# Leaving out semaphore waits that other waits imply, on all engines of a fused decoder block

## The diff under test

A wait is left out at a line of the source when, at each place where that line runs, its condition already follows from other waits: a later signal of the same engine has been waited for, or the signalling step itself comes after it. The order of the steps, the signals, the buffers and the work stay as they were. Waits go on all engines: 49 lines on TensorE, 18 on VectorE, 26 on ScalarE, 12 on GpSimd and 4 on the DMA queue. Many of them act in the first turns alone. The core of the diff:

```diff
 # TensorE
             def a_A(r):
                 pe.wait_ge(on.a_qbd, upto(r))
-                if r > 0:
-                    pe.wait_ge(on.a_oT, upto(r - 1))
-                    pe.wait_ge(on.a_oTl, upto(r - 1))
...
             def a_wo(r):
-                pe.wait_ge(on.a_oT, upto(r))
                 pe.wait_ge(on.a_oTl, upto(r))
-                if r > 0:
-                    pe.wait_ge(on.x_prob, upto(r - 1, NU))
                 tokens_halves(X0, oT, wo).then_inc(on.a_wo_ps, 1)
...
             def x_s(r, u):
                 if u == 0:
-                    pe.wait_ge(on.x_q, upto(r))
                     pe.wait_ge(on.x_ql, upto(r))
                     pe.wait_ge(on.x_kbd, upto(r, QU + KC))
-                    pe.wait_ge(on.x_neg, upto(r))
...
             def f_gate(r):
-                pe.wait_ge(on.xnT["f"], upto(r))
                 pe.wait_ge(on.f_xnTl, upto(r))
-                if r > 0:
-                    pe.wait_ge(on.f_sT, upto(r - 1, TC))
-                    pe.wait_ge(on.f_sTl, upto(r - 1, TC))
...
             def f_u0(r):
-                pe.wait_ge(on.xnT["f"], upto(r))
-                pe.wait_ge(on.f_xnTl, upto(r))
                 f_up(0, F0, fwu).then_inc(on.f_u_ps, 1)
...
             def f_st(r, c):
                 pe.wait_ge(on.f_sw, upto(r, TC, c + 1))
-                pe.wait_ge(on.f_su, upto(r, TC, c + 1))
...
             def f_yy(r, c):
-                if r == 0:
-                    pe.wait_ge(w_hi, 14)
-                    pe.wait_ge(w_lo, 14)
-                pe.wait_ge(on.f_sT, upto(r, TC))
                 pe.wait_ge(on.f_sTl, upto(r, TC))
-                pe.wait_ge(on.f_s, upto(r, TC))
...
 # VectorE
             def norm_ve(s, r):
                 dve.wait_ge(on.mv[s], upto(r, 2))
-                if r > 0:
-                    dve.wait_ge(on.shift[s], upto(r - 1))
...
             def x_soft(r, u):
                 dve.wait_ge(on.x_s_ps, upto(r, NU, u + 1))
-                if u >= 2:
-                    dve.wait_ge(on.x_prob, upto(r, NU, u - 1))
-                elif r > 0:
-                    dve.wait_ge(on.x_prob, upto(r - 1, NU, NU - 1 + u))
...
             def x_on(r):
                 dve.wait_ge(on.x_av_ps, upto(r, 2))
                 dve.wait_ge(on.x_rT, upto(r))
-                if r > 0:
-                    dve.wait_ge(on.x_oT, upto(r - 1))
-                    dve.wait_ge(on.x_oTl, upto(r - 1))
...
 # ScalarE
             def x_prob(r, u):
                 act.wait_ge(on.x_max, upto(r, NU, u + 1))
-                if c == 1:
-                    act.wait_ge(on.x_pT_ps, upto(r, NU, last))
-                elif r > 0:
-                    act.wait_ge(on.x_pT_ps, upto(r - 1, NU, QU + last))
-                if c == 1:
-                    act.wait_ge(on.x_sum, upto(r, NU, u - QU + 1))
-                elif r > 0:
-                    act.wait_ge(on.x_sum, upto(r - 1, NU, u + QU + 1))
...
             def x_pt(r, u):
                 act.wait_ge(on.x_pT_ps, upto(r, NU, u + 1))
-                if r > 0:
-                    act.wait_ge(on.x_av_ps, upto(r - 1, 2, 1 + u % QU // 2))
-                elif u == 0:
+                if r == 0 and u == 0:
                     act.wait_ge(kv_out, KV_OUT * NG)
...
 # GpSimd
             def x_kbd(r, m):
-                if r == 0:
-                    pool.wait_ge(ld_v[0], landed(other_weights[0]))
                 pool.wait_ge(k_in[r % 2], loaded(r, 3))
-                if r > 0:
-                    pool.wait_ge(on.x_s_ps, upto(r - 1, NU))
```

More of the change, by code:

```diff
@@ L332, in x_load @@
             def x_load(r):
-                if r > 1:
-                    sp.wait_ge(on.x_neg, upto(r - 2))
                 sp.dma_start(keep[r % 2][:], row_of(a["mask"], r).rearrange("o u (c p) s -> p (o u c) s", p=P)
@@ L364, in g_store @@
                 if n % 2 == 0:
-                    sp.wait_ge(on.g_hi, 2 * (g + 1))
                     sp.wait_ge(on.g_lo, 2 * (g + 1))
@@ L378, in written @@
                 g = ((r + 1) * S2 - 1) // GW
-                if r == 0 or g > (r * S2 - 1) // GW:
-                    sp.wait_ge(kv_out, KV_OUT * (g + 1))
             def x_kin(r):
@@ L395, in x_vbd @@
                     sp.wait_ge(on.x_av_ps, upto(r - 2, 2))
-                else:
-                    sp.wait_ge(v_zero, 2)
                 dst = Vbd[r % 2]
@@ L461, in a_turn @@
                     pe.wait_ge(ld_w[0], landed(weights[0]))
-                if r > 0:
-                    pe.wait_ge(on.a_ktok, upto(r - 1))
                 pe.wait_ge(on.xn["a"], upto(r))
@@ L467, in a_qk @@
             def a_qk(r):
-                if r == 0:
-                    pe.wait_ge(w_hi, 1)
-                    pe.wait_ge(w_lo, 1)
-                pe.wait_ge(on.xnT["a"], upto(r))
                 pe.wait_ge(on.a_xnTl, upto(r))
@@ L479, in a_v @@
                 if r == 0:
-                    pe.wait_ge(w_hi, 2)
                     pe.wait_ge(w_lo, 2)
@@ L498, in a_s @@
                 if r == 0:
-                    pe.wait_ge(w_hi, 3)
                     pe.wait_ge(w_lo, 3)
@@ L504, in a_g @@
             def a_g(r):
-                if r == 0:
-                    pe.wait_ge(w_hi, 4)
-                    pe.wait_ge(w_lo, 4)
                 pe.wait_ge(on.a_Eraw, upto(r))
@@ L511, in a_c @@
             def a_c(r):
-                if r == 0:
-                    pe.wait_ge(w_ready, 4)
                 pe.wait_ge(on.a_gate, upto(r))
-                pe.wait_ge(on.a_Ehi, upto(r))
                 pe.wait_ge(on.a_Elo, upto(r))
@@ L526, in a_et @@
                 pe.wait_ge(on.a_rC, upto(r, TC))
-                pe.wait_ge(on.a_E, upto(r))
                 turn(E0, E[r % 2]).then_inc(on.a_ET_ps, 1)
@@ L540, in a_ktok @@
             def a_ktok(r):
-                pe.wait_ge(on.a_kr, upto(r))
                 pe.wait_ge(on.a_vtok, upto(r))
@@ L563, in a_state @@
                 pe.wait_ge(on.a_ktok, upto(r))
-                pe.wait_ge(on.a_vtok, upto(r))
                 pe.wait_ge(on.a_A, upto(r, TC, 1))
@@ L618, in a_wo @@
             def a_wo(r):
-                if r == 0:
-                    pe.wait_ge(w_hi, 5)
-                    pe.wait_ge(w_lo, 5)
-                pe.wait_ge(on.a_oT, upto(r))
                 pe.wait_ge(on.a_oTl, upto(r))
-                if r > 0:
-                    pe.wait_ge(on.x_prob, upto(r - 1, NU))
                 tokens_halves(X0, oT, wo).then_inc(on.a_wo_ps, 1)
@@ L641, in g_mm @@
                         pe.wait_ge(on.g_lo, 2 * (g - 1) + i + 1)
-                        pe.wait_ge(on.g_hi, 2 * (g - 1) + i + 1)
                     else:
@@ L656, in x_q @@
             def x_q(r):
[L657 to L660, removed]
                 pe.wait_ge(on.x_xnTl, upto(r))
@@ L689, in x_pt @@
                     pe.wait_ge(on.x_pT, upto(r, NU, u))
-                elif r > 0:
-                    pe.wait_ge(on.x_x2, upto(r - 1))
-                else:
-                    pe.wait_ge(on.g_lo, 2 * NG)
                 for i, t in enumerate(GROUPS[u % QU]):
@@ L699, in x_av @@
                 if g == 0:
-                    if r > 0:
-                        pe.wait_ge(on.x_on, upto(r - 1))
-                    else:
-                        pe.wait_ge(on.g_v, 2 * NG)
                     pe.wait_ge(vbd_in[r % 2], loaded(r, len(V_PIECES)))
@@ L722, in x_proj @@
             def x_proj(r):
[L723 to L726, removed]
                 pe.wait_ge(on.x_oTl, upto(r))
@@ L737, in f_gate @@
             def f_gate(r):
-                if r == 0:
-                    pe.wait_ge(w_hi, 8)
-                    pe.wait_ge(w_lo, 8)
-                pe.wait_ge(on.xnT["f"], upto(r))
                 pe.wait_ge(on.f_xnTl, upto(r))
-                if r > 0:
-                    pe.wait_ge(on.f_sT, upto(r - 1, TC))
-                    pe.wait_ge(on.f_sTl, upto(r - 1, TC))
                 for k in range(KC):
@@ L766, in f_u0 @@
             def f_u0(r):
-                if r == 0:
-                    pe.wait_ge(w_hi, 10)
-                    pe.wait_ge(w_lo, 10)
-                pe.wait_ge(on.xnT["f"], upto(r))
-                pe.wait_ge(on.f_xnTl, upto(r))
                 f_up(0, F0, fwu).then_inc(on.f_u_ps, 1)
             def f_v0(r):
-                if r == 0:
-                    pe.wait_ge(w_hi, 12)
-                    pe.wait_ge(w_lo, 12)
                 pe.wait_ge(on.f_logit, upto(r))
@@ L785, in f_v1 @@
             def f_v1(r):
-                pe.wait_ge(on.f_sT, upto(r, TC, 1))
                 pe.wait_ge(on.f_sTl, upto(r, TC, 1))
@@ L891, in w_tri @@
                     return
-                dve.wait_ge(ld_w[0], landed(weights[0]))
-                dve.wait_ge(ld_w[3], landed(weights[3]))
                 dve.tensor_copy(tri_r[:], tri_raw).then_inc(w_ready, 1)
@@ L957, in a_rc @@
             def a_rc(r, c):
-                if r == 1:
-                    dve.wait_ge(w_lo, 13)
                 dve.wait_ge(on.a_C_ps, upto(r))
-                if r > 1:
-                    dve.wait_ge(on.a_qn, upto(r - 2))
```

(67 more changed lines are left out.)

## The program it belongs to

```python
def reference(x, ctx, mask, ...):
    x = x + attn(layernorm(x), ...)             # gated slot attention, 4 heads, 64 slots
    x = x + xattn(layernorm(x), ctx, mask, ...) # cross attention, 16 heads of 16, softmax
    x = x + ffn(layernorm(x), ...)              # 8 experts of 64, the best 2 of each token
    return x

def attn(h, ...):
    q, k, v = (silu(short_conv(h @ W)) for W in (Wq, Wk, Wv))
    q, k = rope(q, k)
    s = clip(h @ Ws, -32, 32)
    z = cumlogsumexp(s)
    # two scans with s_norm = exp(s - z) and g = exp(z_prev - z):
    #   ok = q . sum(k s_norm);  qv = softmax(ok);  o = qv . sum(s_norm v)
    return (rmsnorm(o) * gnorm_w * silu(h @ Wg)) @ Wo
```

## The kernel as it stood

| | before |
|---|---|
| median of 3 runs | 1489.39 us (1489.23 to 1491.44) |
| profiled execution | 1486.03 us, span 1484.2 us |
| TensorE (PE) busy | 1417.3 us, 95% |
| weight loads (PEld) busy | 1196.2 us, 81% |
| VectorE (DVE) busy | 1284.2 us, 87% |
| ScalarE (ACT) busy | 961.5 us, 65% |
| GpSimd (POOL) busy | 848.1 us, 57% |
| mean granted clock of TensorE | 0.995 |
| instructions | 32018 |

### Profiler output for the unedited kernel

How to read it: one execution, slowest core, us unless ns; L and a number is a source line. 1 busy time by engine, 2 the same in 40 slices (tenths; PEclk the granted TensorE clock), 3 DMA queues, 4 the chain that set the end, 5 groups by cost and what they waited for, 6 DMA issues and landing times. The chain is left out here.

```text
span 1484.2 us, 32018 instructions
## 1 busy us (share of the span) xinstructions
PE 1417.3 (95%) x10392; PEld 1196.2 (81%) x10392; DVE 1284.2 (87%) x3262; ACT 961.5 (65%) x2499; POOL 848.1 (57%) x1002
## 2 busy tenths in 40 slices
PE   7989999999999999999999999999999999999885
PEld 5777888888888888888888888888888888888764
DVE  5788889998888999888899998899988889998763
ACT  4567666766766666766666676667667666766651
POOL 3455566655566665556666655656565566655430
PEclk9999999999999999999999999999999999999999
DMA  8520111000111000011100001110101111000000
GB/s 232 168 59 11 25 25 24 17 23 11 25 24 25 21 21 16 18 25 25 25 18 23 14 21 24 25 25 17 24 10 25 24 25 24 18 22 12 8 11 15
DMA packets 112820, 44.55 MB, mean 30 GB/s; under 512 B 86160, under 2 KB 108816, under 8 KB 112656
## 3 DMA queue, kind: packets, MB, share of 16 engines
q1 hardware_dynamic: 112656, 42.51, 11.4%
HBM read 26.22 MB, written 16.25 MB: 29 GB/s over the span
## 5 line engine op out<-in xcount | busy, mean ns | idle before, releaser
L1437 ACT ACTIVATE x_prob<-bank,x_nmax 128x77 f32<-128x77 f32 x1024 | 247.5, 325 | 58.1 <-DVE x_nmax L1073 55.9
L939 DVE SCALAR_TENSOR_TENSOR a_conv<-a_raw,cw,a_conv 128x256 f32<-128x256 f32 x384 | 158.2, 478 | 1.7 <-POOL a_conv L1587 1.7
L1073 DVE TENSOR_REDUCE x_nmax<-bank 128x4 f32<-128x308 f32 x256 | 120.2, 469 | 35.9 <-PE bank L432 35.6
L1448 ACT ACTIVATE x_probT<-bank 128x256 f32<-128x256 f32 (+1 forms) x256 | 114.6, 448 | 56.1 <-PE bank L695 56.1
L1624 POOL TENSOR_TENSOR a_orinv<-a_ove,mhalf 128x8 f32<-128x8 f32 x32 | 53.3, 1666 | 150.4 <-DVE a_ove L1010 150.4
L1672 POOL TENSOR_TENSOR f_s<-f_s,f_wt 128x512 f32<-128x512 f32 x64 | 66.8, 1043 | 117.8 <-DVE f_s L1178 93.3
L695 PE MATMUL bank<-ident,x_prob 128*128 128x128 f32 x640 | 113.2, 274 | 2.0 <-ACT x_probT L1448 1.6
L1082 DVE TENSOR_REDUCE x_sum<-x_prob 128x4 f32<-128x308 f32 x256 | 110.8, 462 | 2.7 <-ACT x_prob L1437 2.7
L963 DVE RECIPROCAL a_rC<-bank 128x256 f32<-128x256 f32 x64 | 111.9, 1750 | 0.7 <-PE bank L432 0.6
L432 PE MATMUL bank<-x_K_bd,x_Q_stack 128*128 128x308 f32 x256 | 99.3, 388 | 6.1 <-ACT x_prob L1437 3.4
L1616 POOL TENSOR_TENSOR a_okn<-a_okn,a_okmax 128x512 f32<-128x512 f32 x32 | 33.4, 1043 | 123.7 <-DVE a_okmax L988 123.7
(11 more groups left out here) (273 smaller groups left out, 5281.4 us busy)
## 6 DMA issues: line engine op xcount, KB each, us to landing
x<-in_x SPq DMA_DIRECT2D x32, 256.0 KB, 2.6
out<-x SPq DMA_DIRECT2D x32, 256.0 KB, 2.1
x_K_stack<-k_hi SPq DMA_DIRECT2D x64, 77.0 KB, 2.5
k_hi<-f_sT_hi SPq DMA_DIRECT2D x5, 512.0 KB, 2.8
k_lo<-f_sT_lo SPq DMA_DIRECT2D x5, 512.0 KB, 3.8
v_tok<-x_probT SPq DMA_DIRECT2D x10, 256.0 KB, 4.0
x_KT_lo<-k_lo SPq DMA_DIRECT2D x32, 77.0 KB, 2.2
x_Vbd<-v_tok SPq DMA_DIRECT2D x128, 9.6 KB
```

The costliest lines, as they stand in the source:

```text
L939: stt(conv[:, j, :], raw[:, j, i:i + T], cw[:, j, i:i + 1], conv[:, j, :], ALU.mult, ALU.add).then_inc(on.a_conv, 1)
L1073: dve.tensor_reduce(nmax[:, u % 2, :], X0[:, 0:UH * S2].rearrange("p (h s) -> p h s", h=UH), AX.X, ALU.min).then_inc(on.x_max, 1)
L1437: ins = act.activation(prob[:, col:col + S2], X0[:, i * S2:(i + 1) * S2], ACT.Exp, scale=-1.0, bias=nmax[:, u % 2, i:i + 1])
L1448: act.activation(probT[:, g[0]:g[-1] + 1, c * P:(c + 1) * P], X1[:, 0:len(g) * P].rearrange("p (h t) -> p h t", h=len(g)), ACT.Copy).then_ ...
```

## Expected

TensorE was taken to bound the kernel. About 900 waits at 0.034 us would be 30 us, a sixth of it exposed: 5 us off 1489 us gives 1484 us, range 1473 to 1489.8 us.

## Timing with the edit

The edit hardly moved the run time (-0.39%).

| | before | after |
|---|---|---|
| median of 6 runs | 1489.31 us (1488.78 to 1493.93) | 1483.78 us (1483.29 to 1488.14) |
| ratio | | 0.9961, 95% interval 0.9944 to 0.9977 |
| profiled execution | 1486.03 us, span 1484.2 us | 1483.37 us, span 1481.6 us |
| instructions | 32018 | 29134 |

What follows compares the result with a forecast made beforehand.

Steps and rivals of the forecast that it cites:

- a satisfied wait costs nothing where the queue runs ahead: Second half of the experts' last projection: behind four waits, its first product starts 0.12 us after the one before, cost nothing.
- after a blocking wait I also see little: ScalarE's exponentials: of the scores, two satisfied waits, starts 0.03 us after the maximum; of the gate, one wait, 0.04 us.
- ScalarE, VectorE and GpSimd give nearly nothing: Waits left out on these three engines: claimed to give nearly nothing, and VectorE's steps already overlap.
- the price and the sum: TensorE's sequencer where behind: 0.034 us an instruction, about 900 waits, 30 us; a sixth taken as exposed, 5 us.
- the other side: None exposed, earlier VectorE and ScalarE starts crowd shared buffers: 0.1 us lost each batch row, 1492.5 us; slower 0.07.

## Afterwards

### Why the prediction was right in its number and wrong in its mechanism

The forecast was 1484 us, within 1473 to 1489.8 us, and faster at a chance of 0.56; 1483.78 us was measured, 0.9961 of before. The direction and the size hold. How the 5 us were derived does not.

**The main cause.** The loop of the kernel has one turn for each batch row, and the change gains 0.15 to 0.19 us in each of 29 full turns, 4.4 to 5.5 us. In a few steps the wait that ended last stood in a semaphore instruction ahead of the step, because a satisfied wait came before it in the source and was the one that the step's first instruction carried. On TensorE such a step started 116 ns after its operand was ready, and 52 ns when the late wait was the only one; on ScalarE the copy of the queries started 97 ns after the modelled end of its product, and 37 ns without the satisfied wait. The change took the satisfied waits away there. A kernel that kept every wait and only put the late one first in twelve steps took 1482.65 us, 0.9954 of before, with a turn of 43.40 us (before: 43.58 us). The changed kernel with one satisfied wait put back in each of four steps, 127 instructions of 2884, had a turn of 43.61 us and took 1487.92 us.

**Right: a satisfied wait costs nothing where the queue runs ahead.** The forecast said so from the second half of the experts' last projection, which stood behind three waits in each turn (the forecast counted four), and its first product still starts 0.12 us after the one before. That most of the 2884 instructions are worth nothing is shown by the kernel that kept them all and was as fast.

**Wrong: "after a blocking wait I also see little".** This was read from the exponential of the scores, which starts 0.03 us after the maximum with two extra waits. It is true there, before and after the change. But in that step the late wait is first in the source, so the extra ones were over ahead of it. The example was the one kind of step that could not show the cost. A step further up the same path showed it: VectorE's low half ended at 729.05 us and the load of the query projection started at 729.17 us, put down to "issue".

**Wrong: ScalarE, VectorE and GpSimd give nearly nothing.** With their waits alone left out a turn is 0.05 us shorter (43.53 against 43.58 us) and the time 0.9988 of before. The likely part is ScalarE's copy of the queries, which starts 60 ns earlier and lies on the way from TensorE's query projection over VectorE's low half to the scores: VectorE's wait for it is 1.89 us there against 1.95 us before. TensorE's waits alone give 0.11 us.

**Wrong: the price and the sum.** The forecast took 0.034 us, the spacing of TensorE's shortest products and loads, for each of 900 waits on TensorE, 30 us, and guessed that a sixth was exposed. Leaving them out removed 588 semaphore instructions on TensorE (1076 less 488), and most of these had cost nothing. Four late waits carry the gain: on TensorE the query projections of both attentions (116 to 52 ns) and the experts' gate (71 to 52 ns), on ScalarE the copy of the cross attention's queries (97 to 37 ns). Added up that is 64 + 64 + 19 + 60 = 207 ns a turn; 0.15 to 0.19 us came out, and where the rest went is open. A sum of 5 us from the wrong parts matched by chance.

**A late wait also has to lie on the chain that sets the turn.** Five more starts in a turn became earlier by about as much and gave nothing: on ScalarE the copies of the first attention's projections (two) and of its keys and the exponential of its slots (each 97 to 37 ns), on TensorE the output projection of the cross attention (117 to 53 ns). The kernel with the four waits put back kept all five of these early starts, and its turn was 43.61 us against 43.58 us before (its gate started 44 ns later than before). Timelines of VectorE and of the weight loads around the output projection, before, then after:

```profile
722.63 0.66 DVE L886 TENSOR_TENSOR x_oT_lo<-x_o,x_oT_hi 128x512 fp32r<-128x512 f32 x1
...
723.40 0.19 PEld L432 LDWEIGHTS bank<-xwp_hi,x_oT_hi 128*128 128x128 f32 x1
```

```profile
721.14 0.66 DVE L810 TENSOR_TENSOR x_oT_lo<-x_o,x_oT_hi 128x512 fp32r<-128x512 f32 x1
...
721.86 0.19 PEld L425 LDWEIGHTS bank<-xwp_hi,x_oT_hi 128*128 128x128 f32 x1
```

What it gained is given back in TensorE's next step, the transposes of the values, which wait for ScalarE: that wait between 120 and 1400 us grew from 5.7 to 7.6 us in 28 places, 0.07 us each. It is 7.6 us with the four waits put back as well, and 5.8 us where TensorE's waits all stand. The wait lines before, after, and with the four waits put back:

```profile
PE bank L536 <- ACT a_ET L1361: 5.7, 28, 0.2
PE bank L432 <- DVE x_xnT_lo L886: 5.0, 28, 0.3
```

```profile
PE bank L514 <- ACT a_ET L1230: 7.6, 28, 0.3
```

```profile
PE bank L515 <- ACT a_ET L1233: 7.6, 28, 0.3
```

TensorE's stop of 0.18 us for the low half of the cross attention, the second line of before, is no longer listed after.

**Right: no dependency moved, so the other side had little to it.** The order of the engines' work is the same before and after, and the forecast's way to a slower kernel, 0.1 us more for each batch row, did not come: a turn became shorter by 0.15 us.

The Trainium skill says, on the page "Perfetto Trace Analysis", in the section "Identifying Dependency Chains", that an instruction which waits on several engines may have EventSemaphore instructions in front of it for the conditions that it doesn't hold itself. The traces agree: 3820 of them before and 936 after. The runs here show that only the few with the late condition in them cost time.

### What to carry to other kernels

Where a step waits for several semaphores, put the one that ends last first in the source: here that alone gave the whole gain, with nothing left out (1482.65 us against 1483.78 us). In a profile, look for gaps before a weight load or a product that are put down to "issue" while a producer ended some 0.1 us earlier, and look for them on the chain of steps that sets the turn; five starts off that chain came some 60 ns earlier here and gave nothing. And test a cost on a step of the kind that can have it: one step in which the late wait comes first says nothing of those in which it comes second.

### What the runs showed of the hardware that was not expected

- A late wait in a semaphore instruction ahead of its step cost 64 ns on TensorE (116 against 52 ns, from the end of VectorE's result to the weight load) and 60 ns on ScalarE (97 against 37 ns, from the modelled end of the product). At the experts' gate it was 71 ns in the kernel before, where the late wait shared its semaphore instruction with another, and 115 ns with a single wait in one; why is open.
- Such an instruction cost nothing that the time shows when its condition was already met and the engine was still busy: 3820 of them in the kernel with only the order changed, at 1482.65 us.
- The start of the same program differed by 2.9 us between two profiles (GpSimd's power for row 3 of the batch at 186.91 and 189.82 us). Half of it arises in the first 16 us: TensorE's products with 256 columns first follow each other every 0.21 us and later every 0.12 us, and in the second profile this came later, so that four products with 512 columns took 2.63 us there (12.51 to 15.14) in place of 1.47 us (12.42 to 13.89). Timelines of TensorE in the first and in the second profile of the kernel before:

```profile
12.42 2.04 PE L432 MATMUL bank<-x_prob,xwk 128*128 128x512 f32 x4
13.89 0.68 PE L432 MATMUL bank<-a_xnT_hi,wv_hi 128*128 128x256 f32 x1
14.41 0.28 PE L432 MATMUL bank<-a_xnT_lo,wv_hi 128*128 128x256 f32 x1
```

```profile
12.51 3.42 PE L432 MATMUL bank<-x_prob,xwk 128*128 128x512 f32 x4
15.14 0.91 PE L432 MATMUL bank<-a_xnT_hi,wv_hi 128*128 128x256 f32 x1
15.88 0.28 PE L432 MATMUL bank<-a_xnT_lo,wv_hi 128*128 128x256 f32 x1
```

- The turns agreed far better, 43.58 and 43.59 us in the two profiles of the kernel before and 43.43 and 43.40 us in the two of the changed one. The turn is the better measure of a change of a third of a per cent.
- Executions of one kernel differed with the mean granted clock: 22 of the kernel before on one chip took 1489.15 us at 0.994 or 0.995 (median of 6), 1491.16 us at 0.993 (13) and 1493.86 us at 0.990 (3), a spread as large as the gain of the change.
